# A DLRM tower on one core: order of the first loads, splits to PSUM first, and a 12th table by lookup in the first supertile

**Profiler page.** One profiled execution on the slowest core, in us unless ns is written; L12 is line 12 of the kernel. 1 busy time (PEld: TensorE's weight loads), 2 busy tenths in 40 slices (PEclk: granted clock), 3 DMA queues, 4 the chain that ended last, 5 costly groups with the idle time before them and its releaser, 6 DMA issues.

```text
span 377.3 us, 9238 instructions
## 1 busy us (share of the span) xinstructions
PE 344.9 (91%) x3768; PEld 300.3 (80%) x3768; DVE 216.1 (57%) x460; ACT 107.6 (29%) x200; POOL 268.3 (71%) x272
## 2 busy tenths in 40 slices
PE   2789779789999999999999999998999999997996
PEld 2466557678888889999977889987887889986885
DVE  2889897441399993332299992222399992222100
ACT  2645461222312112333211213332311113322222
POOL 5877777777777777777787777777787777777200
PEclk9989999999999999999999999999999999999899
DMA  7999944565757311455658412455557311444220
GB/s 195 266 213 222 217 98 117 147 140 127 164 121 177 102 47 53 87 127 126 130 121 165 122 47 54 98 127 127 128 122 170 109 47 52 97 106 101 62 42 21
DMA packets 71138, 45.24 MB, mean 120 GB/s; under 512 B 53100, under 2 KB 59628, under 8 KB 71096
## 3 DMA queue, kind: packets, MB, share of 16 engines
q1 hardware_dynamic: 60578, 25.80, 31.9%
q0 software_dynamic: 8448, 17.32, 18.5%
q10 hardware_dynamic: 2070, 1.53, 1.7%
HBM read 38.75 MB, written 5.87 MB: 118 GB/s over the span
## 4 chain that ended last, share of the span: by engine, by line
PE 73%; DMA 9%; issue 6%; POOL 4%; DVE 3%; ACT 3%; SPq 1%; ACTq 1%; POOLq 0%
PE ps_hot L707 17%; PE ps_hot L709 17%; PE ps_tr_h L764 9%; PE ps_hot L751 7%; PE ps_tr_h L735 7%; PE ps_dot_h L751 6%; PE ps_dot_h L786 5%; POOL rows L474 4%; DMA dots<-in_tbl 3%; DMA w<-in_tbl 3%; DVE onehot L519 3%; PE ps_hot L724 2%; PE ps_hot L725 1%; PE ps_dot_h L807 1%; ACT eT L617 1%
## 5 line engine op out<-in xcount | busy, mean ns | idle before, releaser
L474 POOL DMA_INDIRECT rows<-in_tbl,cold_ids x264 | 267.4, 1013 | 82.5 <-issue 70.4
L519 DVE TENSOR_SCALAR onehot<-hot_ids,row_number 125x512 fp32r<-125x512 int32 x336 | 147.7, 493 | 5.2 <-PE ps_hot L709 2.7
L707 PE MATMUL ps_hot<-onehot,table_hi 125*128 125x512 f32 x336 | 134.3, 400 | 17.5 <-DVE onehot L519 12.9
L709 PE MATMUL ps_hot<-onehot,table_lo 125*128 125x512 f32 x336 | 132.8, 395 | 0.0
L707 PEld LDWEIGHTS ps_hot<-onehot,table_hi 125*128 125x128 f32 x336 | 64.2, 191 | 35.9 <-issue 15.6
L709 PEld LDWEIGHTS ps_hot<-onehot,table_lo 125*128 125x128 f32 x336 | 64.3, 191 | 13.0
L535 DVE COPY eT<-ps_tr_h 128x512 f32<-128x512 f32 (+1 forms) x36 | 23.3, 648 | 64.4 <-PE ps_tr_h L735 64.4
L625 ACT COPY eT<-ps_hot 128x512 f32<-128x512 f32 x40 | 26.5, 665 | 103.0 <-PE ps_hot L709 103.0
L764 PE MATMUL ps_tr_h<-zT,w 128*128 128x128 f32 x360 | 50.3, 280 | 3.5 <-issue 3.5
L764 PEld LDWEIGHTS ps_tr_h<-zT,w 128*128 128x128 f32 x360 | 45.3, 194 | 4.4 <-issue 4.3
L735 PE MATMUL ps_tr_h<-ident,rows 128*128 128x128 f32 x264 | 41.5, 280 | 3.1 <-DMA rows<-in_tbl,cold_ids 2.3
(11 more groups left out here) (45 smaller groups left out, 145.9 us busy)
## 6 DMA issues: line engine op xcount, KB each, us to landing
hot_ids<-in_hot_ids SPq DMA_DIRECT2D x40, 256.0 KB
dots_scratch<-dots SPq DMA_DIRECT2D x62, 87.8 KB
rows<-in_tbl,cold_ids POOLq DMA_INDIRECT x264, 2.6
zT<-dots_scratch SPq DMA_DIRECT2D x47, 58.5 KB
w<-in_tbl SPq DMA_DIRECT2D x3, 448.0 KB
dots<-in_tbl SPq DMA_DIRECT2D x2, 560.0 KB
dots<-in_tbl SPq DMA_DIRECT2D x2, 448.0 KB
w<-in_tbl SPq DMA_DIRECT2D x1, 560.0 KB
```

What stands on the lines that cost most here:

```text
L474: pool.indirect_dma_start(out=rows[k % NR][:, f, :], out_offset=None, in_=x["cold"][f][:, :], in_offset=bass.IndirectOffsetOnAxis(ap=cold_ ...
L519: dve.tensor_scalar(onehot[:, c % NO, :], hot_ids[h % NI][0:CR, :], row, None, ALU.is_equal).then_inc(onehot_ready, 1)
L707: pe.matmul(ps_hot[h % 2][:, :], table_hi[:, c, :], onehot[:, c % NO, :], start=(c == FROM[h]), stop=False)
L709: pe.matmul(ps_hot[h % 2][:, :], table_lo[:, c, :], onehot[:, c % NO, :], start=False, stop=(c == FROM[h + 1] - 1)).then_inc(onehot_used, 1)
```

**Old kernel.**

| what | value |
|---|---|
| time, median of 3 runs | 378.53 us (377.16 to 382.86) |
| the profiled execution's own time | 379.24 us |
| its span on the core | 377.3 us |
| PE busy | 344.9 us, 91% |
| DVE busy | 216.1 us, 57% |
| ACT busy | 107.6 us, 29% |
| POOL busy | 268.3 us, 71%, 264 gathers in it |

**Reference program.**

```python
e = jnp.stack([tbl_0[ids[:, 0]], ..., tbl_26[ids[:, 26]]], axis=1)   # 2048 x 27 x 128
dot = jnp.einsum('bnd,bmd->bnm', e, e)
z = dot.reshape(2048, 27 * 27)[:, [i * 27 + j for j in range(1, 27) for i in range(j)]]
h = jnp.concatenate([z, dense_ctx], axis=1)
h = jnp.maximum(h @ W_top1 + b_top1, 0.0)    # 367 -> 512
h = jnp.maximum(h @ W_top2 + b_top2, 0.0)    # 512 -> 256
y = h @ W_top3
```

**Modification.** There are three parts. The first loads are issued in the order of need: SyncE holds table 2 until both halves of table 0 have landed and the ids of table 3 until table 1 has; ScalarE issues table 3 after its first splits; the half-time ids and the later cold ids go out after the hot tables. ScalarE copies the high part of a table to PSUM first, where VectorE reads it, and to `table_hi` second, with a semaphore of its own. And table 16 (1250 rows, 10 chunks), gathered before, is looked up in the first supertile, in the storage that the half-time table takes afterwards; in the other three it is gathered as before. The half-time table's split waits for that lookup, and two groups of tile 0's transposes stand between the two lookups.

```diff
-COLD = [f for f in range(NF) if f not in HOT and f != HALF] + [HALF]
+EXTRA = 16
+COLD = [f for f in range(NF) if f not in HOT + [HALF, EXTRA]] + [EXTRA, HALF]
-TABLES = HOT + [HALF]
+TABLES = HOT + [EXTRA, HALF]
-PLACE = [h % NB for h in range(NH)] + [3]
+PLACE = [h % NB for h in range(NH)] + [3, 0]
+def gathers(n):
+    return AT_EXTRA if n == 0 else NC - 1 if n < NHALF else NC
...
             load_table(sp, 0, 1)
             load_hot_ids(0, 1)
+            sp.wait_ge(first_ready[1], 32)
             load_table(sp, 2)
             load_hot_ids(0, 2)
+            sp.wait_ge(raw_ready[1], 32)
             load_hot_ids(0, 3)
-            load_half_ids(0)
-            sp.dma_start(cold_ids[:, ST:, :], x["cold_ids"][:, ST:, :]).then_inc(cold_ids_ready[1], 16)
...
                 if first:
+                    load_half_ids(0)
+                    sp.dma_start(cold_ids[:, ST:, :], x["cold_ids"][:, ST:, :]).then_inc(cold_ids_ready[1], 16)
...
             def split_high(h, part=0):
                 a, b = part_of(h, part)
+                if h == NH + 1:
+                    act.wait_ge(onehot_used, chunks_of(1))
                 act.wait_ge(raw_ready[h] if h else first_ready[part], 32)
-                high = act.copy(in_table(table_hi, h, part), staging[h][:, a:b])
+                if h > 2:
+                    act.wait_ge(lo_ready, splits(h - 2))
                 if h:
-                    if h > 2:
-                        act.wait_ge(lo_ready, splits(h - 2))
-                    high = act.copy(apart[h % 2][:, 0:CHUNKS[h]].bitcast(f32r), staging[h])
-                high.then_inc(hi_ready, 1)
+                    act.copy(apart[h % 2][:, 0:CHUNKS[h]].bitcast(f32r), staging[h]).then_inc(hi_ready, 1)
+                    act.copy(in_table(table_hi, h, part), staging[h][:, a:b]).then_inc(hi_kept, 1)
+                else:
+                    act.copy(in_table(table_hi, h, part), staging[h][:, a:b]).then_inc(hi_ready, 1)
...
+            def extra_out():
+                act.copy(eT[:, :, :, AT_EXTRA, :], ps_hot[0][:, 0:2 * P].rearrange("d (i q b) -> d i q b", i=2, b=2))
+                act.copy(h2[:, :, :], ps_hot[0][:, 2 * P:4 * P].rearrange("d (i s) -> d i s", i=2))\
+                   .then_inc(extra_read, 1)
+            def extra_to_tile(t):
+                act.wait_ge(dot_done, NB_DOT * (t - 1))
+                act.copy(eT[:, t % 2, :, column0(t) + AT_EXTRA, :],
+                         h2[:, t % 2, :].rearrange("d (q b) -> d q b", b=2)).then_inc(extra_ready, 1)
...
                 if first:                                    # ScalarE, first supertile
+                    split_high(NH + 1)
+                    extra_out()
...
             load_table(act, 1)
-            load_table(act, 3)
             split_high(0, 0)
             split_high(0, 1)
+            load_table(act, 3)
...
                 if first:                                    # VectorE
                     split_low(NH)
-                if not gathered(n):
+                    extra_onehots()
+                    half_onehots(n, 0, range(NO // 2))
+                    split_low(NH + 1)
+                    half_onehots(n, 0, range(NO // 2, NX // 2))
+                elif not gathered(n):
                     half_onehots(n, 0, range(NX // 2))
...
+            def extra_lookup():
+                pe.wait_ge(hot_read[0], hot_uses(0, NH))
+                pe.wait_ge(lo_ready, splits(NH))
+                pe.wait_ge(hi_kept, NH)
+                for k in range(NX):
+                    pe.wait_ge(onehot_ready, NCH + k + 1)
+                    of = onehot[:, k % NO, :]
+                    pe.matmul(ps_hot[0][:, :], table_hi[:, NCH + k, :], of, start=(k == 0), stop=False)
+                    pe.matmul(ps_hot[0][:, :], table_lo[:, NCH + k, :], of, start=False, stop=(k == NX - 1))\
+                      .then_inc(onehot_used, 1)
...
                     if first:                                # half_lookup, c == 0
-                        pe.wait_ge(lo_ready, splits(NH))
+                        pe.wait_ge(extra_read, 1)
+                        pe.wait_ge(lo_ready, splits(NH + 1))
+                        pe.wait_ge(hi_kept, NH + 1)
...
                 lookups(n, first)                            # TensorE, supertile
+                if first:
+                    extra_lookup()
+                    for g in range(2):
+                        transposes(n, 0, g)
                 if not gathered(n):
                     half_lookup(n, 0, first)
```

More of the change, by code:

```diff
@@ L36 @@
 CHUNKS = [TABLE_ROWS[f] // CR for f in TABLES]
-FROM = [sum(CHUNKS[:h]) for h in range(NT + 1)]
+FROM = [sum(CHUNKS[:h]) for h in range(NH + 1)] + [sum(CHUNKS[:NH])]
 NCH = FROM[NH]
@@ L73 @@
 PART_ROWS = [TG * BACK, NC - 1 - TG * BACK]
+AT_EXTRA = NC - 2
 NR = 3
@@ L101, in within_reach @@
     for k in range(NS * ST):
-        for f in range(NC if k // ST >= NHALF else NC - 1):
+        for f in range(gathers(k // ST)):
             begun.setdefault((k, f // TG), step)
@@ L110, in within_reach @@
             step += 1 if n else FIRST_CHUNK
+            chunks.append(step)
+        for c in range(0 if n else NX):
+            step += 1
             chunks.append(step)
@@ L155, in dlrm_tower @@
         eT = sb("eT", [P, 2, P // 2, NF + NH, 2])
-        table_hi = sb("table_hi", [CR, FROM[NT], P], f32r)
-        table_lo = sb("table_lo", [CR, FROM[NT], P], f32r)
+        table_hi = sb("table_hi", [CR, NCH + NX, P], f32r)
+        table_lo = sb("table_lo", [CR, NCH + NX, P], f32r)
         rows = [sb(f"rows{i}", [P, NC, P]) for i in range(NR)]
@@ L212, in dlrm_tower @@
         hi_ready = sem("hi_ready")
+        hi_kept = sem("hi_kept")
         lo_ready = sem("lo_ready")
@@ L219, in dlrm_tower @@
         half_read = sem("half_read")
+        extra_read = sem("extra_read")
+        extra_ready = sem("extra_ready")
         hot_read = [sem(f"hot_read{i}") for i in range(2)]
@@ L273, in landed @@
         def landed(n, part):
-            return 16 * (PART_ROWS[part] * (n + 1) + part * gathered_before(n + 1))
+            return 16 * (PART_ROWS[part] * (n + 1) + part * (gathered_before(n + 1) - 1))
         def groups(n):
@@ L298, in ids_uses @@
         def ids_uses(n, h):
-            return len(range(h % NI, NH, NI)) * n + h // NI
+            return len(range(h % NI, NH, NI)) * n + h // NI + (1 if n and h % NI == NH % NI else 0)
         def chunks(h):
@@ L317, in in_table, with chunks_of @@
             a, b = part_of(h, part)
-            return table[:, FROM[h] + a:FROM[h] + b]
+            at = min(FROM[h], NCH)
+            return table[:, at + a:at + b]
+        def chunks_of(n):
+            return NCH * n + (NX if n else 0)
         def halves(n, c):
@@ L327, in dlrm_tower, with group @@
         LAST = [(NS - 1, t) for t in range(ST)]
-        def group(g):
-            return range(TG * g, min(TG * g + TG, NC))
+        def group(n, g):
+            return range(TG * g, min(TG * g + TG, gathers(n)))
         def load_table(engine, h, part=0):
@@ L368, in load_half_ids @@
             def load_half_ids(n):
-                ids = x["hot_ids"][NH:NH + 1, bass.ds(n * (ST * P), ST * P)].rearrange("a s -> (a s)")
+                ids = x["hot_ids"][NH + 1:NH + 2, bass.ds(n * (ST * P), ST * P)].rearrange("a s -> (a s)")
                 sp.dma_start(half_ids[:, :], ids.partition_broadcast(P)).then_inc(half_ids_ready, 16)
@@ L374, in load_weights @@
                 sp.wait_ge(lo_ready, splits(NH))
+                sp.wait_ge(hi_kept, NH)
                 at = 0
@@ L388, in supertile @@
             def supertile(n, first=False, final=False):
-                for h in range(NI, NH):
+                for h in range(NI, NH + 1 if first else NH):
                     if first:
                         sp.wait_ge(lo_ready, splits(BEFORE[h]))
+                        if BEFORE[h]:
+                            sp.wait_ge(hi_kept, BEFORE[h])
                         load_table(sp, h)
-                    wait(onehot_ready, NCH * n + FROM[h - NI + 1])
+                    wait(onehot_ready, chunks_of(n) + FROM[h - NI + 1])
                     load_hot_ids(n, h)
                 if first:
-                    sp.wait_ge(lo_ready, splits(BEFORE[NH]))
-                    load_table(sp, NH)
+                    load_half_ids(0)
+                    sp.dma_start(cold_ids[:, ST:, :], x["cold_ids"][:, ST:, :]).then_inc(cold_ids_ready[1], 16)
+                    sp.wait_ge(lo_ready, splits(BEFORE[NH + 1]))
+                    sp.wait_ge(hi_kept, BEFORE[NH + 1])
+                    load_table(sp, NH + 1)
                     load_weights()
                 if not final:
-                    wait(onehot_ready, NCH * (n + 1))
+                    wait(onehot_ready, chunks_of(n + 1))
                 for t in range(ST):
@@ L463, in _ @@
                 n0, t0 = (k - NR) // ST, (k - NR) % ST
-                for f in range(NC if gathered(n) else NC - 1):
+                for f in range(gathers(n)):
```

(38 more changed lines are left out.)

**Effect.** Slower: a run takes 1.6% more time than it did.

The changed kernel takes 1.0162 times as long as the kernel before, with a 95% interval of 1.0108 to 1.0217. On 378.53 us that is 384.7 us; on 378.29 us, the median of ten runs of the kernel before, it is 384.4 us. Either way it is about 6 us slower. The median of all ten runs is 386.26 us; three of them had a lower granted clock (0.974 to 0.978), and the ratio leaves these out. The profiled execution took 385.37 us, its span 383.4 us.

The account below looks back on a forecast made before the run. After the first supertile TensorE was taken to bound the kernel, gathers just beside it. 5.8 + 3 - 3 - 0.5, about 5 us later, less 2.3 us at the end, was given as 2.5 us over 378.5: 380.8 us, range 376.5 to 384.5.

Parts of the forecast that it names:

- the extra round: First supertile, VectorE: the 12th table adds a split of 1.47 us and ten one-hots of 4.28 us, some 5.8 us.
- the hand-over: Before the half lookup: ScalarE's copies and evictions take 3.7 us, transposes cover about 0.8 us, nearly 3 us of wait remain.
- that wait can vanish: Last tile: with four gathers fewer, TensorE's 2.34 us wait for gathered rows can go, 2.3 us at most.
- 3 us from the start: Start: loads by need and PSUM split first gain about 2 us, a shorter pause at the third table perhaps 1 us.
- the tables' arrival: First supertile: lookups go at VectorE's pace, and the arrival of the tables isn't the limit; no size given.
- 0.5: First supertile, TensorE: the four dropped gathers take 0.5 us of transposes away.

**Why the prediction was right in its direction and too small in its size.**

The main cause of the measured 6 us is the 12th table's lookup. With the new load order and the split to PSUM alone, the kernel took 1.0001 times the time of the kernel before (0.9971 to 1.0031); with the 12th table added, 1.0162. That loss has two parts that experiments took away one after the other: gathers held back by a pacing rule, about 3.0 us, and the hand-over of a shared storage, about 2.4 us. Each is known to some 2 us only. What remains, 1.0018 (0.9978 to 1.0058), is within the uncertainty.

- **Right: the extra round.** The forecast was a split and ten one-hots on VectorE, 5.8 us; measured 1.47 + 4.31 = 5.78 us, on the path.

- **Right in kind, too long: the hand-over.** The forecast was 3.7 us of ScalarE's work with nearly 3 us of new wait, as the half-time table can be split only when the extra lookup has ended. ScalarE's chain ran from 65.42 to 68.38 us, 2.96 us, as its two evictions took 0.38 and 0.37 us and not 0.6 us each; TensorE sat idle for 2.23 us of it. With that wait taken out, and the gathers' lead doubled on both sides, the ratio fell from 1.0082 to 1.0018, which is 2.4 us; some of that may be half clock, as the profile that kept the wait has such a stretch behind it. The mechanism was told incompletely: VectorE had a leg of the same length. A separate place for the 12th table, written over table 0 whose later lookups then read other rows, freed ScalarE alone; it left the pause at 2.24 us and the ratio at 1.0156.

- **Wrong: "that wait can vanish".** The prediction took 2.3 us off, since four gathers fewer would end TensorE's last wait for rows, 2.34 us. The wait grew to 2.89 us. GpSimd must not run too far ahead of TensorE: a pacing rule holds each group of gathers until given products are done. In the profile of the kernel before this never held a gather; the margin was down to 3.9 us late in the kernel. TensorE's delay and the gathers' own start 5.0 us earlier used it up: GpSimd stood still for 10.1 us more than usual, twice the 5.0 us that it saved, and its last gather started 5.0 us later. With the rule's lead doubled and nothing else changed, the last gather started 8.5 us earlier, the wait was gone and the ratio fell from 1.0162 to 1.0082, 3.0 us. The same constant in the kernel before gave 0.9964 (0.9923 to 1.0006), so a small part of the gain may belong to the longer lead in any kernel. The prediction checked the length of the gather stream and not its waits.

- **Wrong in its reason and too large: 3 us from the start.** The third table was to be split about 2 us earlier. It was split at 16.60 us in place of 15.34 us, and with the same loads in four other kernels at 14.78 to 16.26 us: no gain on the whole. Holding the later loads back left the DMA engines at a share of 0.69 between 8 and 12 us, where it was 1.04 before; later, between 15 and 30 us, they were full in both cases (1.06 before, 1.04 now). That the gap delayed the third table is likely and not shown. The Trainium skill, in "Trainium Kernel Development and Optimization", section "Key Constraints", says that DMAs from the queues of SyncE, ScalarE and GpSimd run on the same 16 engines and interleave; a share of about 1 for the whole set, with table loads and gathers under way, agrees. The pause at the third table grew too, from 2.02 to 3.75 us, with a longer stretch at half clock behind it, so that the changed kernel was no earlier at table 9 (54.31 us, 54.56 us before). What the term is worth is known roughly: without the 12th table the same loads and splits reached table 9 at 51.95 us, in three more kernels at 50.94 to 51.61 us, and the kernel before, with a longer lead for its gathers, at 52.58 us. The means of two profiles with the old loads and five with the new are 1.6 us apart, an estimate from values that scatter by 2.0 and 3.4 us. And without the 12th table the gain didn't reach the time: TensorE waited 5.1 us for rows in place of 2.3 us.

- **Read too simply: the tables' arrival.** The prediction held that it is no limit in the first supertile. That is so at table 9. In the profile of the kernel before, tables that arrived late had cost TensorE pauses of 1.93 and 1.25 us before that.

- **The sum.** The terms 5.8 + 2.9 - 3 - 0.5 - 2.3 give 2.9 us, not the 2.5 us that the prediction states, and its 380.8 us is 2.3 us over 378.5. Measured were 6.2 us on 378.53 us. The gathers' wait that didn't vanish (2.3 us), and the start's gain, nearly all of it missing in the profiled execution, are more than the difference; the hand-over, 0.7 us shorter than forecast, is on the other side. On 378.53 us the measured time is 384.7 us, 0.2 us above the stated range of 376.5 to 384.5 us; on the later median of 378.29 us it is 384.4 us, just inside. The median of all runs, 386.26 us, lies above it.

- **Not separated: the clock.** The changed kernel's runs differ with TensorE's mean granted clock: 381.51 us at 0.996, 382.56 to 384.18 us at 0.991, 385.86 to 386.74 us at 0.982. Runs of the kernel before at 0.991, taken later beside the experiments, lie between 376.62 and 381.53 us. The means at 0.991, 383.5 us of four runs and 378.8 us of eight, are 4.7 us apart, so most of the loss stands at the same granted clock, an estimate; what more time at half clock adds was not taken away by itself.

**What to carry to other kernels.**

Where two streams end within 3 us of each other, work moved from one to the other gains only if both stay free to run. Before counting on the shorter one, list every wait of it on the longer one, pacing rules included, with the margin of each: here the gathers' start on the products they wait for, which was 11.4 us early in the kernel and 3.9 us late in it, met 6.5 us of delay on one side and a stream 5.0 us shorter on the other. Where a storage is shared in time, follow the hand-over on every engine that takes part; with two legs of one length, removing one alone (ScalarE's, here) moved nothing. And take the start of a kernel from more than one profile: two profiles with the same first loads differed by 2.1 us before the half lookup.

**What the runs showed of the hardware that was not expected.**

A pause of TensorE may or may not be followed by a stretch at half clock, and its length doesn't decide that in these runs. The changed kernel in windows of 2 us (window and length, then the busy time of PE, PEld, DVE, ACT and POOL, the granted clock, the DMA share, GB/s):

```profile
20.00:22.00 2.00, 0.75 (x2) 0.68 (x3) 0.46 (x2) 1.11 (x3) 1.39 (x3) 0.50 1.09 284
22.00:24.00 2.00, 2.00 (x7) 1.52 (x6) 0.97 (x2) 2.00 (x3) 1.64 (x2) 0.50 1.04 237
24.00:26.00 2.00, 2.00 (x6) 1.60 (x5) 1.47 (x3) 0.39 (x1) 1.45 (x2) 0.50 1.03 279
```

After 3.75 us of idleness the granted clock is 0.50, the 1.2 GHz level, until 26 us. The kernel before had a mean of 0.57 from 20 to 24 us after a pause of 2.02 us; without the 12th table, a longer pause of 2.72 us at the same place was followed by 1.00. What TensorE did before the pause differed: the first lookups are spaced 0.43 us from matmul to matmul, as in the stretch at 0.50, and there the full spacing of 0.23 us came only at 12.6 us, in the changed kernel and the kernel before by about 11 us. Two more kernels, which reached it at 14.3 and 14.5 us, kept 1.00 behind their pauses of 1.47 and 1.42 us. That this decides it isn't shown. With the lead doubled the half clock came behind the hand-over as well (0.64 and 0.51 between 71 and 75 us), where the first products took 2.92 us in place of 1.83 us. The Trainium skill, in "TensorE: Matmul & The Clock Gate", section "Part 1: The HAM clock gate", says that the engine runs at half rate by default, that activity releases the throttle, and that the moment of the transition varies from run to run. The rows agree: with the same loads, full clock was back at about 26 us in the changed kernel and at 24 us with the lead doubled. For reading two traces it means that a difference of 1 to 3 us after a pause may be the clock's and not the change's.
